# Sandwich of linear attention and a token-shift feed-forward, one core: the second to last batch's feed-forward placed after the last output chunk, with own buffers for the last batch

## What was changed

In `final`, batch 7's chunks are no longer split: a new `end_project_out` multiplies each gated chunk in plain float32 with a copy of `Wo` that keeps a buffer of its own, so `round_o` and `rest_o` of batch 7 go. Of its eight multiplications by z, four stay on VectorE and four go to GpSimd (`end_gate_z`). The k, r and v products of batch 6's feed-forward (`tail_k`, `tail_r`, `tail_v`) and its `mix` and `moments_mix` move behind the last output chunk, in among the closing chain; `warm_end` is no longer called. The closing chain writes into slices of z and e and into statistics of its own, so its waits for batch 6's buffers go. In every batch, z goes out in one transfer (all 32 rows of a group, where 16 are used) and comes back in four (a new order of heads in the mask makes each 4 KB contiguous), 5 in place of 12. The orders of steps in `first`, `body` and `final` are changed on all engines; for example `project_g(b, 1)` and `(b, 2)` move to the next body, and `denominators` ahead of `tail_attn`.

```diff
-            denmask[D * s:D * s + D, j, head_of(j, s)] = 1.0
+            h = head_of(j, s)
+            denmask[D * s:D * s + D, j, NC * (h % 2) + h // 2] = 1.0
...
-        wo_f = th[:, NC - 2:NC, :].rearrange("p s n -> p (s n)")
+        wo_f = sb("wo_f", [P, HD])[:, :]
...
-                for t in range(NT):
-                    sp.dma_start(z_all[:, P * t:P * t + P], recip[DW * t:DW * t + H, :]).then_inc(z_out, 16)
-                need(sp, z_out, b, 16 * NT, 16 * NT)
+                sp.dma_start(z_all.rearrange("h (t n) -> t h n", t=NT), recip[:, :]).then_inc(z_out, 16)
+                need(sp, z_out, b, 16, 16)
                 for i in range(QUADS):
-                    for s in range(2):
-                        sp.dma_start(z[D * s:D * s + D, 2 * i:2 * i + 2, :],
-                                     z_all.rearrange("(c s) n -> s c n", s=2)[s:s + 1, 2 * i:2 * i + 2, :]
-                                     .to_broadcast([D, 2, T])).then_inc(z_in[i], 16)
+                    sp.dma_start(z[:, 2 * i:2 * i + 2, :].rearrange("p c n -> p (c n)"),
+                                 z_all[0:H, :].rearrange("(s a c) n -> s a (c n)", s=2, a=1)[:, :, 2 * T * i:2 * T * (i + 1)]
+                                 .to_broadcast([2, D, 2 * T])).then_inc(z_in[i], 16)
...
+            def end_project_out(c):
+                if c == 0:
+                    pe.wait_ge(x1_ready, NT * (B - 1))
+                    pe.wait_ge(wo_cent, 2)
+                if c % 2:
+                    pe.wait_ge(last["o"], c // 2 + 1)
+                else:
+                    pe.wait_ge(o_ready, NC * (B - 1) + c // 2 + 1)
+                pe.matmul(dbank[:, :], wo_f[:, P * c:P * c + P], o[:, c, :],
+                          start=c == 0, stop=c == NC - 1).then_inc(o_used, 1)
...  # TensorE, final()
-                project_out(B - 1, 0)
+                end_project_out(0)
+                end_project_out(1)
+                tail_x2(B - 2)
+                end_project_out(2)
...
+                end_project_out(7)
+                end_attn(0)
                 tail_k(B - 2)
-                project_out(B - 1, 1)
-                project_out(B - 1, 2)
+                end_attn(1)
                 tail_r(B - 2)
                 tail_v(B - 2)
-                project_out(B - 1, 3)
...
-                end_attn(0)
-                end_attn(1)
-                warm_end()
                 end_x2(0)
...  # VectorE, final()
-                mix(B - 2)
-                moments_mix(B - 2)
                 end_moments_attn(0)
                 end_moments_attn(1)
                 end_residual1(0)
                 end_moments_x1(0)
                 end_residual1(1)
+                mix(B - 2)
+                moments_mix(B - 2)
+                end_norm_x1(0)
                 end_moments_x1(1)
-                end_norm_x1(0)
+                end_zero()
                 end_norm_x1(1)
...  # GpSimd
+            def end_gate_z(c):
+                pool.wait_ge(gn_ready, NC * (B - 1) + c + 1)
+                pool.wait_ge(z_in[c // 2], 16 * B)
+                pool.tensor_tensor(o[:, c, :], th[:, c, :], z[:, c, :], ALU.mult).then_inc(last["o"], 1)
...  # GpSimd, final(): eight rest_o(B - 1, c) and rsqrt_mix(B - 2) go from here
+                end_gate_z(1)
+                end_gate_z(3)
+                end_gate_z(5)
+                end_gate_z(7)
                 end_rsqrt_attn(0)
                 end_rsqrt_attn(1)
                 end_rsqrt_x1(0)
+                rsqrt_mix(B - 2)
                 end_rsqrt_x1(1)
```

More of the change, by code:

```diff
@@ L128, in sandwich @@
         w_f = {n: tail[:, 2 * i:2 * i + 2, :].rearrange("p s n -> p (s n)") for i, n in enumerate("kqgv")}
-        wo_f = th[:, NC - 2:NC, :].rearrange("p s n -> p (s n)")
+        wo_f = sb("wo_f", [P, HD])[:, :]
         wo_mean = sb("wo_mean", [P, NC])
-        last_x1, last_y = x_res[1], x2n
+        last_x1 = x_res[1]
+        last_at, last_xr, last_xk, last_rt, last_pk, last_pr = (z[:, n, :] for n in range(6))
+        last_x2n = last_y = z[:, 6, :].rearrange("p (t c) -> p t c", c=C)
+        last_relu, last_kact, last_mixt = (e[:, n, :] for n in range(3))
+        last_mixc = e[:, 3, :].rearrange("p (t c) -> p t c", c=C)
+        stats4, mv4, rstd4 = sb("stats4", [P, NT, 6]), sb("mv4", [P, NT, 2]), sb("rstd4", [P, NT])
+        var_eps4 = sb("var_eps4", [P, NT])
         stats1, mv1, rstd1 = sb("stats1", [P, NT, 6]), sb("mv1", [P, NT, 2]), sb("rstd1", [P, NT])
@@ L184, in sandwich @@
             "attn", "attn_tr", "st1", "st2", "st3", "var1", "var2", "var3", "ve1", "ve2", "ve3", "rs1", "rs2", "rs3", "x1", "x2n",
-            "x2_tr", "pk", "pr", "xk", "xr", "mk", "mr", "r", "relu", "kact", "mv", "mix", "mix_c", "y")}
+            "x2_tr", "o", "zero", "pk", "pr", "xk", "xr", "mk", "mr", "r", "relu", "kact", "mv", "mix", "mix_c", "y")}
         last_attn, last_x2, last_k = bank[0:2], bank[2:4], bank[4:6]
@@ L512, in end_attn @@
                 pe.wait_ge(last["attn"], h + 1)
-                transposes_half(last_attn[h], lambda t: attn_t[:, P * t:P * t + P], h, last["attn_tr"])
+                transposes_half(last_attn[h], lambda t: last_at[:, P * t:P * t + P], h, last["attn_tr"])
             def end_x2(h):
                 pe.wait_ge(last["x2n"], h + 1)
-                transposes_half(last_x2[h], lambda t: x2n[:, t, :], h, last["x2_tr"])
+                transposes_half(last_x2[h], lambda t: last_x2n[:, t, :], h, last["x2_tr"])
             def end_k(h):
                 pe.wait_ge(last["xk"], h + 1)
-                product_half(last_k[h], 1, xk, h, last["mk"])
+                product_half(last_k[h], 1, last_xk, h, last["mk"])
             def end_r(h):
                 pe.wait_ge(last["xr"], h + 1)
-                token_product(last_r[h], 0, xr, range(NT)[tiles(h)]).then_inc(last["mr"], 1)
+                token_product(last_r[h], 0, last_xr, range(NT)[tiles(h)]).then_inc(last["mr"], 1)
             def end_v(h):
@@ L532, in end_v @@
                     pe.wait_ge(last["xr"], 1)
-                token_product(last_v[h], 2, k_act, range(NT)[tiles(h)]).then_inc(last["mv"], 1)
+                token_product(last_v[h], 2, last_kact, range(NT)[tiles(h)]).then_inc(last["mv"], 1)
             def first():
                 warm_start()
+                transpose_x0(0)
                 centre("k", 0)
+                centre("k", 1)
                 transpose_x0(1)
-                transpose_x0(0)
-                centre("k", 1)
                 centre("q", 0)
@@ L546, in first @@
                 project_k(0, 0, 3)
-                centre("g", 0)
                 project_k(0, 0, 4)
-                centre("g", 1)
                 project_k(0, 0, 5)
                 project_k(0, 0, 6)
+                centre("g", 0)
+                centre("g", 1)
+                add_ktx(0, 0)
                 project_k(0, 0, 7)
-                add_ktx(0, 0)
+                add_ktx(0, 1)
                 centre("v", 0)
-                add_ktx(0, 1)
                 add_ktx(0, 2)
-                add_ktx(0, 3)
                 centre("v", 1)
@@ L560, in first @@
                 project_q(0, 0, 1)
+                transpose_wm()
+                add_ktx(0, 3)
+                project_q(0, 0, 2)
+                project_q(0, 0, 3)
                 add_ktx(0, 4)
                 add_ktx(0, 5)
-                project_q(0, 0, 2)
-                project_q(0, 0, 3)
-                add_ktx(0, 6)
                 project_q(0, 0, 4)
                 project_q(0, 0, 5)
-                transpose_wm()
+                add_ktx(0, 6)
                 add_ktx(0, 7)
@@ L611, in body @@
                 add_ktx(b, 7)
+                project_out(b - 1, 0)
                 if two:
                     tail_k(b - 2)
-                project_out(b - 1, 0)
+                project_q(b, par, 4)
+                project_q(b, par, 5)
                 project_out(b - 1, 1)
-                project_q(b, par, 4)
+                project_out(b - 1, 2)
                 if two:
@@ L632, in body @@
                 project_out(b - 1, 7)
-                project_g(b, par, 1)
-                project_g(b, par, 2)
+                denominators(b)
                 tail_attn(b - 1)
-                denominators(b)
             def final():
+                project_g(B - 2, 0, 1)
+                transpose_x(B - 1)
+                project_g(B - 2, 0, 2)
                 project_g(B - 2, 0, 3)
                 project_g(B - 2, 0, 4)
-                transpose_x(B - 1)
                 project_g(B - 2, 0, 5)
                 project_g(B - 2, 0, 6)
+                numerators(B - 2, 0, ybank[2:4])
+                numerators(B - 2, 1, (dbank, sbank), other=True)
                 project_g(B - 2, 0, 7)
-                numerators(B - 2, 0, ybank[2:4])
                 project_k(B - 1, 1, 0)
                 project_k(B - 1, 1, 1)
-                numerators(B - 2, 1, (dbank, sbank), other=True)
+                numerators(B - 2, 2, ybank[2:4])
```

(231 more changed lines are left out.)

122 lines of the change are left out of this document (41 added, 81 removed).

## What the kernel has to compute

```python
# n = layernorm over the channels
q, k, g = elu(n(x) @ Wq) + 1, elu(n(x) @ Wk) + 1, sigmoid(n(x) @ Wg + bg);  v = n(x) @ Wv
kv = sum_n k v^T (per head);  z = 1 / max(q . sum_n k, 1e-6)
x = x + n((q kv / 8 * z * g) @ Wo)                      # attention
y = n(x);  y_prev = y one token earlier (0 for the first)
xr, xk = mu_r * y + (1 - mu_r) * y_prev, mu_k * y + (1 - mu_k) * y_prev
out = x + n(sigmoid(xr @ W_r^T) * (relu(xk @ W_k^T) ** 2 @ W_v^T))
```

## Where the time went without the edit

| what | value |
|---|---|
| median of 3 runs | 364.44 us (362.78 to 366.93) |
| the profiled execution's own time | 360.85 us |
| its span in the profile | 359.0 us |
| TensorE busy | 339.1 us (94%) |
| VectorE busy | 287.4 us (80%) |
| ScalarE busy | 268.8 us (75%) |
| GpSimd busy | 241.8 us (67%) |
| granted TensorE clock, mean | 0.99 |

### Its profile

The page is one execution under the profiler, slowest core; times in us unless marked ns, Lnnn a source line. Parts: engine busy times, 40 slices in busy tenths (PEclk is TensorE's granted clock), DMA queues, the critical chain, the costliest instruction groups (busy, mean ns, idle before and its releaser), DMA issues. The chain is left out here.

```text
span 359.0 us, 7656 instructions
## 1 busy us (share of the span) xinstructions
PE 339.1 (94%) x2271; PEld 243.0 (68%) x2271; DVE 287.4 (80%) x691; ACT 268.8 (75%) x476; POOL 241.8 (67%) x252
## 2 busy tenths in 40 slices
PE   5999999999999999999999999999999989997753
PEld 4776667775888578875788477865788458754533
DVE  5877399769987899869887899779986898579665
ACT  6976786668976898679876898679868897658322
POOL 2481469926976678946976677856975479826833
PEclk9999999999999999999999999999999999999996
DMA  7500190009300580009200670019100750066001
GB/s 259 144 3 1 46 231 22 1 6 222 73 0 3 124 204 0 3 18 229 79 0 0 146 179 0 0 42 238 47 3 4 171 123 4 2 160 136 3 1 58
DMA packets 26752, 26.79 MB, mean 75 GB/s; under 512 B 3553, under 2 KB 18017, under 8 KB 26722
## 3 DMA queue, kind: packets, MB, share of 16 engines
q1 hardware_dynamic: 26048, 26.03, 30.1%
q10 hardware_dynamic: 674, 0.40, 0.4%
HBM read 24.06 MB, written 2.36 MB: 74 GB/s over the span
## 5 line engine op out<-in xcount | busy, mean ns | idle before, releaser
L1632 POOL TENSOR_TENSOR k_lo<-k,k_hi 128x512 fp32r<-128x512 f32 x64 | 88.0, 1399 | 28.1 <-ACT k_hi L801 27.9
L1638 POOL TENSOR_TENSOR o_lo<-gate_out,o_hi 128x512 fp32r<-128x512 f32 x64 | 86.3, 1377 | 13.0 <-ACT o_hi L834 13.0
L809 ACT ACTIVATE e<-bank,minus 128x512 f32<-128x512 f32 x64 | 43.5, 686 | 22.7 <-PE bank L280 21.8
L1253 DVE TENSOR_TENSOR gate_out<-gate_out,z 128x512 f32<-128x512 f32 x64 | 54.5, 888 | 0.5 <-DMA z<-z_all 0.2
L278 PE MATMUL bank<-xt_hi,whi 128*128 128x512 f32 x128 | 53.7, 419 | 0.0
L1215 DVE SCALAR_TENSOR_TENSOR q<-e,bank 128x512 f32<-128x512 f32 x64 | 43.5, 682 | 12.5 <-ACT e L809 11.7
L820 ACT ACTIVATE gate_out<-bank,bias 128x512 f32<-128x512 f32 x64 | 42.1, 689 | 13.9 <-PE bank L280 13.5
L280 PE MATMUL bank<-xt_hi,wlo 128*128 128x512 f32 x128 | 50.7, 396 | 0.0
L279 PE MATMUL bank<-xt_lo,whi 128*128 128x512 f32 x128 | 50.6, 396 | 0.0
L795 ACT ACTIVATE e<-bank,minus 128x512 f32<-128x512 f32 x64 | 42.3, 684 | 8.7 <-PE bank L280 8.5
L1209 DVE SCALAR_TENSOR_TENSOR k<-e,bank 128x512 f32<-128x512 f32 x64 | 42.6, 684 | 3.5 <-ACT e L795 3.0
(11 more groups left out here) (124 smaller groups left out, 688.4 us busy)
## 6 DMA issues: line engine op xcount, KB each, us to landing
z<-z_all SPq DMA_DIRECT2D x64, 256.0 KB, 5.4
x_res<-in_L_attn_x_dram SPq DMA_DIRECT2D x8, 256.0 KB, 7.1
x_in<-in_L_attn_x_dram SPq DMA_DIRECT2D x7, 256.0 KB, 6.9
out_dram<-y_out SPq DMA_DIRECT2D x6, 256.0 KB, 6.9
tail<-in_L_attn_Wk_dram SPq DMA_DIRECT2D x1, 512.0 KB, 4.8
tail<-in_L_attn_Wq_dram SPq DMA_DIRECT2D x1, 512.0 KB, 5.8
tail<-in_L_attn_Wg_dram SPq DMA_DIRECT2D x1, 512.0 KB, 6.6
tail<-in_L_attn_Wv_dram SPq DMA_DIRECT2D x1, 512.0 KB, 7.4
```

Source lines behind the costliest of these rows:

```text
L809: act.activation(e[:, c % RING, :], ybank[c % 2][:, :], ACT.Exp, bias=minus1[:, 0:1]).then_inc(eq_ready, 1)
L1253: dve.tensor_tensor(o[:, c, :], th[:, c, :], z[:, c, :], ALU.mult).then_inc(o_ready, 1)
L1632: pool.tensor_tensor(k_lo[:, i % RING, :], k[:, i % RING, :], k_hi[:, i % RING, :].bitcast(F32), ALU.subtract).then_inc(klo_ready, 1)
L1638: pool.tensor_tensor(o_lo[:, c % RING, :], o[:, c, :], o_hi[:, c % RING, :].bitcast(F32), ALU.subtract).then_inc(olo_ready, 1)
```

## A guess before measuring

TensorE was taken to bound the kernel until about 320 us, with the time changing at the end: 6.5 - 3 - 0.5 + 1 = 4 us won, giving 360.2 us, range 356 to 364.

## Measured

Run time went up by 49.2%.

| | before | after |
|---|---|---|
| median | 365.35 us (362.78 to 366.93, 4 runs) | 544.56 us (542.70 to 546.87, 4 runs) |
| span of the profiled execution | 359.0 us | 541.1 us |
| TensorE busy | 339.1 us (94%) | 383.7 us (71%) |
| granted TensorE clock, mean | 0.99 | 0.845 |

The ratio is 1.4918, with a 95% interval of 1.4799 to 1.5038. The kernel is slower by half.

The account below looks back on a forecast made before the run.

Parts of the forecast that it names:

- fewer z transfers and new orders should move them by little: In the bodies: no matmul is lost, so time moves by little, provided no reordered step makes TensorE wait; no size given.
- The strongest rival: Six bodies: denominators and transposes behind last output chunk idle TensorE about 1 us each; about 366.5 us; over 1% slower: 0.09.
- TensorE's clock: At the end: without the dummy matmuls the clock, already 0.83 at 345 to 350 us, may fall further; 0.5 us charged.
- The sum for the end: After the bodies: 6.5 us won on the last chunk, less 3 and 0.5, plus 1 given back, net 4 us.
- a last chunk 6.5 us earlier: Batch 7's gated chunks: VectorE ends near 331, GpSimd near 331.5, last chunk ready near 332.5 us, some 6.5 us earlier.
- 2.5 us net in the closing chain: Closing chain: 3 us for batch 6's moved work, 0.5 for the clock, less about 1 from ScalarE's normalisation moved away.
- GpSimd's price: Batch 7's multiplications by z on GpSimd: each priced like a rest, 5.90/4 = 1.5 us, the last ending near 331.5.
- VectorE's first numerator: Batch 7's gating on VectorE: starts some 319 us; eight numerators at 0.68 us, four multiplications at 0.89, ending near 331.
- one float32 product of about 1 us: Last output chunk on TensorE: one float32 matmul of about 1 us after GpSimd's last multiplication, ready near 332.5 us.
- its single terms: Closing chain: batch 6's mix and moments about 2 us, reciprocal root about 1.7, charged 3; clock 0.5; ScalarE gives back 1.

## Afterwards

### Why the prediction was wrong

**The step that failed: "fewer z transfers and new orders should move them by little".** The forecast was 360.2 us (356 to 364); the kernel took 544.6. It put the new transfers at about nothing because they are fewer, 5 in place of 12, without a look at how long their bytes take, and it hedged only against a reordered step that makes TensorE wait. What made TensorE wait was the transfers: each of the four reads of z ran on 2 of the 16 DMA engines, because the first dimension of its source had become 2. While z comes back the DMA share fell from 1.02 to 0.13 and the rate from 233 to 52 GB/s, so that a batch's 2 MB took 40 us, as long as a whole body (one batch's stage) of the kernel before. VectorE's fixed order put that wait (146.3 us in all) ahead of the step on k that TensorE waits for; each body grew from 40.0 to some 61.6 us.

This is shown, not only argued. With the reads cut into halves of 64 partitions, same 4 KB rows, the changed kernel took 359.21 us; with the same halves and only the 64 copies written as 2 times 32 it took 558.5 us; as 4 times 16 it took 425.7 us with a share of 0.26. With the whole z path put back it took 360.34 us, and the z path alone, put into the kernel before, took 582.8 us.

The Trainium skill has this rule in "DMA: Bandwidth & Descriptors", section "Why a DMA increments its semaphore by 16 and not by 1": a DMA runs on the largest number of engines, up to 16, that divides the counts of the slowest dimension (not 1) of both source and destination. The shares of 0.13, 0.26 and 1.01 at counts of 2, 4 and 64 agree with 2, 4 and 16 engines. The Trainium skill also names the trap itself, in "DMA: Bandwidth & Descriptors", section "Rules for kernel authors": an outermost dimension of a size below 16 confines the whole transfer to at most that many engines. The trace agrees for the sizes 2 and 4.

**What could have been read.** The profile before shows a DMA share of 1.02 and 233 GB/s from 44 to 50 us, where the first batch's z came back. These transfers filled the DMA engines, and VectorE waited only 0.2 us for them because they were that fast.

**The strongest rival named the wrong place.** It had the slower outcome come from the denominators and transposes right behind the last output chunk, at 1 us of idle TensorE in each of six bodies. With the reads cut into halves TensorE is busy for 40.00 of 40 us in each of the five stretches from 80 to 280 us, exactly as before, so that loss is not there. For the new orders the forecast held: from the first to the last transfer of z out it is 277.9 us, against 276.0 before.

**TensorE's clock** was priced at 0.5 us for the end alone. In the holes that the late z leaves it falls from 2.4 to 1.2 GHz: behind a wait of 5.99 us TensorE runs at a granted clock of 0.50, and a matmul that took 0.39 us at a clock of 1.00 takes 0.63 us. TensorE's busy time rose from 339.1 to 383.7 us, although it has a few matmuls fewer. The clock is part of the loss, and follows from the waits: over the whole changed kernel its mean was 0.845, and with the reads cut into halves it is back at 0.985.

**The sum for the end** was a last chunk 6.5 us earlier, less 2.5 us net in the closing chain, 4 us in all (364.4 less 4 is 360.4; the forecast says 360.2). It can be checked where the reads are cut into halves, the changed kernel without the fault. These are rows of its end:

```profile
321.33 1.28 DVE L1249 SCALAR_TENSOR_TENSOR gate_out<-gate_out,bank 128x512 f32<-128x512 f32 x2 [1.10 <-PE bank L457]
...
327.20 6.44 POOL L1654 TENSOR_TENSOR gate_out<-gate_out,z 128x512 f32<-128x512 f32 x4
...
330.37 5.32 PE L485 MATMUL bank<-gate_out,wo_f 128*128 128x512 f32 x12
...
335.72 0.66 ACT L900 ACTIVATE z<-bank 128x256 f32<-128x256 f32 x2 [3.71 <-PE bank L485]
...
355.50 0.94 SPq L276 DMA_DIRECT2D out_dram<-z  x2
```

The forecast had the last chunk ready near 332.5 us; the copy that follows it begins at 335.72, 3.5 us earlier than the 339.24 before, not 6.5. GpSimd's price was nearly right (6.44 us for four multiplications, 1.6 us each against 1.5), but VectorE's first numerator came at 321.33 rather than near 319, and GpSimd ended at 333.64 rather than near 331.5. The forecast then charged one float32 product of about 1 us; TensorE worked off the last six back to back in 5.32 us, 0.9 us each, and ended at 335.7, 2.1 us behind GpSimd. The closing chain took 358.3 - 335.7 = 22.6 us against 359.0 - 339.2 = 19.8, 2.8 us longer, where 2.5 net had been charged; its single terms were not measured apart. By the traces that makes 0.7 us in place of 4. The timed medians say more, 359.21 against 366.07 us; so that the forecast of 360.2 lies near what the kernel takes without the fault is not a confirmation of its sum, and where the rest of that gain lies is open.

### What to carry to other kernels

Count the engines of a transfer before counting the transfers: look at the first dimension of both sides as it is written. Here a first count of 64 filled the DMA engines, and counts of 2 and 4 left them at 0.13 and 0.26; where a merge needs a leading 2, keep the two transfers. When a change touches transfers that fill the DMA engines, price them anew by bytes and rate, even where no engine waits for them today. In the profile, a DMA share that sits near 2/16 or 4/16 while somebody waits for that DMA is the sign.

### What was not expected of the hardware

The rate grows less than the number of engines: 46 to 52 GB/s at a share of 0.13, 85 at 0.26, and 228 to 233 at about 1.0. Taken as 2, 4 and 16 engines, that is some 23 to 26, 21 and 14 GB/s for each.

Slow reads also hold up what is issued after them. SyncE needed 17.62 us to issue one store of 256 KB behind them, where it had needed 0.44, and the loads of x landed after a median of 14.9 us instead of 6.6, although neither changed; with the reads cut into halves it is 0.43 and 7.0 us again. "DMA: Bandwidth & Descriptors" of the Trainium skill says, in "Queues, rings and completion order", that each engine takes the work of one queue in order; that agrees with x landing behind z.

The transfer out also got a leading 4 on its DRAM side, yet from its issue to that of the first read it takes 349.06 - 346.55 = 2.5 us, where four transfers took 199.65 - 196.87 = 2.8: this transfer of 64 KB cost no more than the four it replaces.
